# Splitting the weights of Q, K and V once and keeping both parts in DRAM for the second batch

## The diff under test

Each piece of a set is stored to DRAM (`w_d`) once it is split, in batch 0. For batch 1 nothing is loaded into `wraw` and nothing is split: both parts of each piece are read from DRAM into their place in `wh` and `wl`, once the products that used the place are done.

```diff
     follow["whi"] = lambda i, n: [(2, ("wlo", i, n))]
+    follow["wlo"] = lambda i, n: [(2, ("wst", i, n))]
...
     def loaded(i):
+
         while loads[0] <= min(i, B * NW - 1):
             n = loads[0]
-            if n:
+            if 0 < n <= NW:
                 until("wlo", n - 1, 3)
-            step("wload", n)
-            for q in range(4) if n else ():
-                defer(5 + (4 if n > 3 else 1) * q, "whi", n, q)
+            if n < NW:
+                step("wload", n)
+                for q in range(4) if n else ():
+                    defer(5 + (4 if n > 3 else 1) * q, "whi", n, q)
+            else:
+                for q in range(4):
+                    defer(1 + 4 * q, "wpair", n, q)
             loads[0] += 1
+
+    def weighed(i):
+        until(*(("wlo", i, 3) if i < NW else ("wpair", i, 3)))
...
-        until("wlo", 3 * g, 3)
+        weighed(3 * g)
...
-        until("wlo", i, 3)
+        weighed(i)
...
         step("wlo", 0, q)
+        defer(2 + 2 * q, "wst", 0, q)
...
+def of_weights_of(i):
+
+    return ("v_wl", of_split(i)) if i < NW else (f"d_ws{i % 2}", 128 * ((i - NW) // 2 + 1))
+
+
+def of_kept(i):
+
+    return f"d_wk{i % 2}", 128 * (i // 2 + 1)
...
+        w_d = internal("w_d", (2, NW, P, KT, 256))
...
-                        pe.wait_ge("v_wl", of_split(3 * g))
+                        pe.wait_ge(*of_weights_of(3 * g))
...
-                        pe.wait_ge("v_wl", of_split(u))
+                        pe.wait_ge(*of_weights_of(u))
...
                     pool.wait_ge("d_w", 16 * (i + 1))
+                    pool.wait_ge(*of_kept(i - 2))
...
+                elif what == "wst":
+                    i, n = at_
+                    z = slice(2 * n, 2 * n + 2)
+                    sp.wait_ge("v_wl", i * 4 + n + 1)
+                    for part, src in enumerate((wh, wl)):
+                        copy(w_d[part, i, :, z, :], src[:, i % 2, z], f"d_wk{i % 2}")
+
+                elif what == "wpair":
+                    i, n = at_
+                    z = slice(2 * n, 2 * n + 2)
+                    sp.wait_ge(*of_kept(i - NW))
+                    sp.wait_ge(*of_kept(NW - 2 + i % 2))
+                    g, kind = divmod(i - 2, 3)
+                    if kind == 0:
+                        sp.wait_ge("p_v", of_v(g, TT - 1))
+                    else:
+                        sp.wait_ge("p_qk", of_qk(2 * g + 1, kind - 1, 1))
+                    for part, to in enumerate((wh, wl)):
+                        copy(to[:, i % 2, z], w_d[part, i - NW, :, z, :], f"d_ws{i % 2}")
```

More of the change, by code:

```diff
@@ L694 @@
 SEMS += [f"d_wo{half}{n}" for half in range(2) for n in range(2)]
-SEMS += ["d_bk"] + [f"d_b{q}" for q in range(7)] + [f"d_h{i}" for i in range(3)] + [f"d_yi{i}" for i in range(4)] + [f"d_n{t}" for t in range(TT)]
+SEMS += ["d_wk0", "d_wk1", "d_ws0", "d_ws1", "d_bk"] + [f"d_b{q}" for q in range(7)] + [f"d_h{i}" for i in range(3)] + [f"d_yi{i}" for i in range(4)] + [f"d_n{t}" for t in range(TT)]
 def program(nc, x, wqkv, bqkv, wo, bo, wgu, wt, wd, ident, out):
```

## What the kernel has to compute

```python
# x (2, 1024, 1024), qkvw (1024, 3072), ow (1024, 1024), W_gate and W_up (2752, 1024), W_down (1024, 2752)
def attn(x):
    qkv = (x @ qkvw + qkvb).reshape(B, S, 3, 32, 32)
    q, k, v = (jnp.transpose(qkv[:, :, n], (0, 2, 1, 3)) for n in range(3))
    probs = softmax(einsum('bhqd,bhkd->bhqk', q, k) / sqrt(32))
    ctx = einsum('bhqk,bhkd->bhqd', probs, v)
    return transpose(ctx).reshape(B, S, H) @ ow + ob

x = x + attn(layernorm(x))
n = layernorm(x)
x = x + (silu(n @ W_gate.T) * (n @ W_up.T)) @ W_down.T
```

## Baseline

| | |
|---|---|
| median of 3 runs | 3049.85 us |
| the profiled execution | 3051.18 us, span 3049.4 us |
| TensorE busy | 2984.3 us, 98% |
| VectorE, ScalarE, GpSimd busy | 2314.5, 1663.0, 1173.3 us (76, 55, 38%) |
| granted TensorE clock, mean | 0.998 |
| chain of waits, by engine | TensorE 82%, VectorE 13%, ScalarE 2% |
| of it VectorE mx L1327, pl L1349, wl L1299 | 4%, 4%, 1% |
| DMA engines' mean busy share, 60 to 740 us and 740 to 1400 us | 0.39, 0.43 |
| matmul of the first scores (L946), of the gate and up products (L874) | 404 ns, 391 ns mean |

### Profiler output for the unedited kernel

One profiled execution on the slowest core, in us unless ns is written; L12 is line 12 of the kernel. 1 busy time (PEld: TensorE's weight loads), 2 busy tenths in 40 slices (PEclk: granted clock), 3 DMA queues, 4 the chain that ended last, 5 costly groups with the idle time before them and its releaser, 6 DMA issues.

```text
span 3049.4 us, 39070 instructions
## 1 busy us (share of the span) xinstructions
PE 2984.3 (98%) x13728; PEld 2341.1 (77%) x13728; DVE 2314.5 (76%) x3415; ACT 1663.0 (55%) x3039; POOL 1173.3 (38%) x848
## 2 busy tenths in 40 slices
PE   8999999998999999999999999999999999999999
PEld 7777777766777777776667878888878888888787
DVE  6899989898899898898897478866666666555653
ACT  2578778777788877777776143333333333332221
POOL 0234334333344343344342234444344444535730
PEclk9999999999999999999999999999999999999999
DMA  3334334343353534444744836532442223757874
GB/s 119 115 105 132 105 117 124 112 150 94 105 156 112 153 119 133 139 135 129 237 150 130 275 107 207 188 110 104 182 170 104 104 104 116 248 181 253 256 242 134
DMA packets 302211, 453.83 MB, mean 149 GB/s; under 512 B 31744, under 2 KB 175232, under 8 KB 292416
## 3 DMA queue, kind: packets, MB, share of 16 engines
q1 hardware_dynamic: 302016, 451.34, 46.8%
HBM read 306.00 MB, written 144.70 MB: 148 GB/s over the span
## 4 chain that ended last, share of the span: by engine, by line
PE 82%; DVE 13%; ACT 2%; issue 1%; DMA 1%; POOL 0%; SPq 0%; DVEq 0%; ACTq 0%
PE ps L874 19%; PE ps L875 19%; PE ps L876 19%; PE ps L946 6%; PE ps L965 6%; PE ps L977 6%; PE ps L982 6%; DVE mx L1327 4%; DVE pl L1349 4%; DVE wl L1299 1%; ACT ph L1107 1%; ACT pu L1106 1%; PE ps L907 0%; DVE xl L1293 0%; DVE bl L1412 0%
## 5 line engine op out<-in xcount | busy, mean ns | idle before, releaser
L1106 ACT ACTIVATE pu<-ps 128x512 f32<-128x512 f32 x1024 | 617.1, 603 | 327.8 <-PE ps L965 325.0
L1530 POOL TENSOR_TENSOR pl<-pu,ph 128x512 fp32r<-128x512 f32 x315 | 426.6, 1354 | 927.9 <-ACT ph L1107 927.4
L1327 DVE TENSOR_REDUCE mx<-ps 128x1 f32<-128x512 f32 x1024 | 696.9, 684 | 101.2 <-PE ps L946 91.5
L1107 ACT ACTIVATE ph<-ps 128x512 fp32r<-128x512 f32 x1024 | 615.8, 601 | 0.0
L1349 DVE TENSOR_TENSOR pl<-pu,ph 128x512 fp32r<-128x512 f32 x709 | 550.2, 777 | 54.0 <-ACT ph L1107 50.6
L874 PE MATMUL ps<-bh,gh 128*128 128x512 f32 x1208 | 471.7, 391 | 5.9 <-DVE bl L1412 2.5
L876 PE MATMUL ps<-bl,gh 128*128 128x512 f32 x1208 | 470.4, 389 | 0.0
L875 PE MATMUL ps<-bh,gl 128*128 128x512 f32 x1208 | 470.4, 389 | 0.0
L946 PE MATMUL ps<-kst,qst 96*128 96x512 f32 x1024 | 414.1, 404 | 17.2 <-DVE mx L1327 16.7
L965 PE MATMUL ps<-qst,kst 98*128 98x512 f32 x1024 | 408.6, 399 | 5.7 <-ACT ph L1107 3.1
L977 PE MATMUL ps<-ph,vt 128*65 128x512 f32 x1024 | 410.9, 401 | 0.6 <-ACT uu L1113 0.6
(11 more groups left out here) (142 smaller groups left out, 5250.3 us busy)
## 6 DMA issues: line engine op xcount, KB each, us to landing
graw<-in_wgu SPq DMA_DIRECT2D x42, 1024.0 KB, 5.1
sraw<-a_d SPq DMA_DIRECT2D x56, 704.0 KB, 5.0
wraw<-in_wqkv SPq DMA_DIRECT2D x24, 1024.0 KB, 5.4
qst<-q_d SPq DMA_DIRECT2D x192, 128.0 KB, 2.9
kst<-k_d SPq DMA_DIRECT2D x192, 128.0 KB, 3.1
a_d<-hs SPq DMA_DIRECT2D x88, 256.0 KB, 2.1
traw<-in_wd SPq DMA_DIRECT2D x77, 256.0 KB, 5.2
tt<-in_wd SPq DMA_DIRECT2D x77, 256.0 KB, 5.3
```

The source lines that it names most:

```text
L1106: e.activation(pu[sl][:, :], bk[:, :], ACT.Exp, scale=SCALE).then_inc(s["a_p"], 1)
L1107: e.activation(ph[sl][:, :], bk[:, :], ACT.Exp, scale=SCALE).then_inc(s["a_ph"], 1)
L1327: e.reduce_max(mx[:, j % 2, t, half:half + 1], ps[2 + bank_of["a", j, t, half]][:, :], AX.X).then_inc(s["v_mx"], 1)
L1530: e.tensor_tensor(pl[sl][:, :], pu[sl][:, :], ph[sl][:, :], ALU.subtract).then_inc(s["g_pl"], 1)
```

## On the chip

The kernel needs nearly the same time, 0.45% less.

The changed kernel takes 3037.59 us, the median of 6 runs (3033.14 to 3039.93), against 3050.23 us for the kernel before (6 runs, 3049.22 to 3051.66). The medians are 12.6 us apart, 0.41%. The ratio, taken from the means of the runs, is 0.9955, with a 95% interval of 0.9943 to 0.9968: faster by 0.45%. The profiled execution, 3033.14 us, is the fastest of the six, so the pair of traces shows more than the medians do: 18.2 us between the spans.

The account below looks back on a forecast made before the run. TensorE was taken to bound the kernel where the change acts, with VectorE second. From 3049.85 us, 7 us of waits given back and 1 us added for late transfers gave about 3043.5 us, range 3035 to 3052.

Parts of the forecast that it names:

- TensorE sets the time, and VectorE's order is what it waits for: Batch 1's Q, K, V products: TensorE busy 650.2 of 660 us; removed work counts only through VectorE's order.
- The copies on GpSimd and the transfers do not count: Batch 1's removed copies, about 25 us of GpSimd, not waited for by TensorE directly; DMA at 0.43, traffic should fit.
- 7 us given back of the 10.9 us of listed waits: 700 to 1400 us: about two thirds of TensorE's waits for row maxima (6.5 us) and their combination (4.4 us) go.
- No gain from the slightly long matmuls: Score matmuls, 404 ns on average against 390 in the feed-forward part: no gain allowed from them.
- The waits for the turned input (xl) stay: 700 to 1400 us: TensorE's 4.5 us of waits for xl belong to turning the input and stay.
- 1 us for late transfers: Loads of batch 1's split weights from DRAM: up to 1 us lost to transfers that come late.
- The forecast's way to a slower kernel: SyncE stops for products, maxima's small stores late: five 2.6 us waits, gain lost, about 3063 us; slower by over 0.2%: 0.14.

## Review

### Why the forecast was right, and where its sum was short

The measured 3037.59 us lie in the forecast's range of 3035 to 3052, nearer to its fast end than to the 3043.5 us forecast. The main cause of the measured outcome is the 48 subtractions that leave VectorE's queue. The kernel before with only these left out took 3035.05 us against 3050.95 us. The changed kernel with only these put back took 3050.37 us, and with only GpSimd's 48 copies put back 3035.75 us. With the whole change VectorE's busy time fell by 32.2 us and the kernel by 12.6 us: nobody waited for the subtractions' own result, but VectorE was 90% busy there (594.24 of 660 us), and the row maxima that free TensorE's score buffers stood behind them.

- **TensorE sets the time, and VectorE's order is what it waits for.** Right. It was busy 650.23 of the 660 us from 740 to 1400 us before and 658.03 after, and its waits for the maxima and their combination from 700 to 1400 us fell from 10.9 to 2.6 us.
- **The copies on GpSimd and the transfers do not count.** Right. With both the copies and the subtractions put back on top of the new transfers the kernel took 3051.32 us, a ratio of 1.0002 to the kernel before, with the DMA engines at 0.49 instead of 0.43. Batch 0 with its 24 MB of stores took the same 576 us.
- **7 us given back of the 10.9 us of listed waits.** Near: 8.3 us went. This was the forecast's whole gain, and its sum, 6 us net (3049.85 - 7 + 1 is 3043.85, written as about 3043.5), is half of the 12.6 us measured. In the pair of traces the gain up to the last exponential is made of 7.7 us of TensorE's idle time and 3.4 us hidden in its busy time over the projections of batch 1, and of about 2.3 us of listed waits and 1.7 us of clock at the turn to batch 1. The forecast had only waits for the maxima and their combination among these.
- **No gain from the slightly long matmuls.** This step failed. Between the same two exponentials the run got 11.1 us shorter, but TensorE's idle time by only 7.7 us (9.64 to 1.97). The windows of the same work, before and after:

```profile
742.40:1418.90 676.50, 666.86 (x3169) 497.63 (x3168) 607.49 (x974) 540.73 (x1042) 269.48 (x209) 1.00 0.43 129
```

```profile
738.80:1404.20 665.40, 663.43 (x3170) 498.42 (x3169) 574.82 (x934) 540.61 (x1043) 231.97 (x169) 1.00 0.50 147
```

  The other 3.4 us lie in time counted as busy. Dense matmuls start 0.23 us apart and are each drawn 0.39 to 0.40 us long, so they overlap by about 0.16 us, and the first 0.16 us of a late start are not seen as idle. One example in the kernel before: scores started at 1075.24 us, 1.91 us after the start of the matmul ahead of them and so 1.68 us late, and the profile lists a wait of 1.52 us. With 22 waits for the maxima (mx) and their combination (mm) before and 6 after, 16 times 0.16 us is an estimate of 2.6 us of the 3.4. Counted from the starts of all matmuls in the two windows, each against the median distance of its kind, the lateness fell from 19.6 to 8.0 us, 11.6 us: within 0.5 us the whole gain of this stretch is later starts that are gone. The Trainium skill, "Perfetto Trace Analysis", section "Identifying the Most-Contended Engine", says that the matmul busy share is not a good measure of how close a kernel is to its roofline, because pipelined matmuls look smaller in the trace. That busy time misleads agrees with these 3.4 us; but here each record is longer than the distance between starts (0.39 against 0.23 us), not smaller.
- **The waits for the turned input (xl) stay.** This step failed. They fell from 4.5 to 3.0 us, and the turn to batch 1 got 3.9 us shorter. In the kernel before, VectorE around 702 us, and then TensorE:

```profile
702.26 1.09 DVE L1299 TENSOR_TENSOR wl<-wraw,wh 128x512 fp32r<-128x512 f32 x1
703.28 0.27 DVE L1339 CAST mh<-ps 8x128 fp32r<-8x128 f32 x1
703.58 0.28 DVE L1341 TENSOR_TENSOR ml<-ps,mh 8x128 fp32r<-8x128 f32 x1
703.79 0.67 DVE L1293 TENSOR_TENSOR xl<-ps,xh 128x512 fp32r<-128x512 f32 x1
704.51 0.58 PE L874 MATMUL ps<-wh,xh 128*128 128x256 f32 x1 [2.47 <-DVE xl L1293]
704.89 0.41 PE L875 MATMUL ps<-wh,xl 128*128 128x256 f32 x1
```

  and in the kernel after:

```profile
703.10 0.67 DVE L1314 TENSOR_TENSOR xl<-ps,xh 128x512 fp32r<-128x512 f32 x1
...
703.82 0.38 PE L895 MATMUL ps<-wh,xh 128*128 128x256 f32 x1 [1.62 <-DVE xl L1314]
704.04 0.28 PE L896 MATMUL ps<-wh,xl 128*128 128x256 f32 x1
```

  One subtraction stood ahead of the last split of the input and TensorE waited 2.47 us instead of 1.62. In this wait its granted clock fell to the lower level, 1.2 GHz (0.89 and 0.77 of full on average in the two stretches of 5 us from 700 us on, against 1.00 after the change), and the matmuls behind it took 0.41 us instead of 0.28. From 690 to 745 us the waits for xl, mx and mm add up to 6.8 us before and 4.5 us after; with about 1.7 us for the lower clock that makes 4.0 us, where 3.9 us went.
- **1 us for late transfers.** Not seen. Between 1400 and 1800 us TensorE waited once for the small stores, 2.2 us, where it had been 2.6 us before. The forecast's way to a slower kernel was that SyncE stops for the products and the small stores come late; SyncE's waits for the last product matmul came to 2.8 us from 740 to 1400 us, and no wait of TensorE shows them.

Of the 18.2 us between the two profiled spans, 15.2 us had been gained by the last exponential. The other 3.0 us come after the attention, where nothing was changed. There the trace before has one wait of TensorE of 2.9 us, ending near 2865 us, with no releaser shown, against 0.9 us after, and right behind it a stretch of 5 us with a granted clock of 0.70. This is read as spread between executions and not as a part of the change, since the medians differ by only 12.6 us.

### What to carry to other kernels

Work that nobody waits for can still cost time when it stands in the queue of an engine that is 90% busy and releases the bottleneck: here 32 us of VectorE's busy time cost 12.6 us with the whole change, and 15.9 us when the subtractions alone were left out. Price it by the waits of the bottleneck on everything else that this engine does, other lines' waits too, and add the part of each wait that overlapping matmul records hide (0.16 us each here). To tell an engine's room from transfers and order, take out, or put back, one engine's share with nothing waiting for it.

### What the runs showed of the hardware

**At the turn to batch 1 the clock fell only in the kernels with the subtractions.** Window, length, busy TensorE, weight loads, VectorE, ScalarE, GpSimd, then granted clock, DMA share and GB/s, in the kernel before:

```profile
700.00:705.00 5.00, 2.53 (x13) 1.66 (x13) 4.97 (x9) 2.01 (x4) 2.30 (x2) 0.89 0.10 37
705.00:710.00 5.00, 5.00 (x30) 4.68 (x30) 3.47 (x7) 1.09 (x2) 0.00 (x0) 0.77 0.30 100
```

and in the kernel after:

```profile
700.00:705.00 5.00, 3.33 (x20) 2.47 (x21) 4.96 (x8) 2.32 (x5) 1.29 (x1) 1.00 0.52 163
```

The shares missing from 1.00 are 5 times 0.11 and 5 times 0.23, about 1.7 us of full clock. Elsewhere the clock fell with and without them: from 1490 to 1520 us it is 0.94 on average before and after the change. All three kernels with the subtractions in batch 1 show such a fall between 703 and 706 us; the three without them show none there. TensorE was busy 2.5 to 2.8 of the 5 us from 700 us on in the first three, and its longest gap there was 2.2 to 2.5 us; in the others it was busy 3.3 to 3.6 us, with a longest gap of 1.4 to 1.6 us. So a part of the 3.9 us at the turn is a cost that no wait lists. The three traces on either side agree, but no run was made with the wait changed alone, so that the delay brought the clock down is argued from them.

**A VectorE subtraction beside a GpSimd instruction can take twice as long and more; row maxima did not.** The pieces put back, 740 to 1400 us, in the kernel with the subtractions alone (minimum, median, maximum in ns):

```profile
L1328 DVE TENSOR_TENSOR wraw<-wraw x40: 671/682/1702, 781.5 to 1386.0; 128x512 f32<-128x512 f32 x40
```

and with both put back:

```profile
L1329 DVE TENSOR_TENSOR wraw<-wraw x40: 671/817/1760, 783.7 to 1385.0; 128x512 f32<-128x512 f32 x40
```

The median fell from 817 to 682 ns without the copies, yet the kernels took 3051.32 and 3050.37 us. The copies are not the only neighbours: in the kernel with both put back, 13 of the 40 subtractions had no GpSimd instruction beside them and took 677 ns at the median and 685 at most, and the other 27, beside copies, additions or subtractions of GpSimd, up to 1760 ns. The 1024 row maxima of the kernel before, which read the score buffers, never took more than 694 ns, and half of them had a GpSimd instruction beside them. The Trainium skill, "GPSIMD Engine Reference", section "1. Specifications", lists GpSimd's SBUF interfaces as shared with VectorE, with contention against VectorE instructions that have two SBUF inputs; these durations agree with that. That the two kernels take nearly the same time fits the subtraction's place in the queue counting for more than its length; no run changed the length alone.
